# Four accumulator banks in the edge walks, overlapped groups in the node phases, and rotation batches prepared one stretch earlier, in a four-layer graph network

## The diff under test

The walks use four PSUM banks and four one-hot tiles; VectorE adds step u and then makes the one-hot tiles of step u + 4, and TensorE no longer waits for the adds by themselves. The step list holds two steps in one word, loaded once for both. ScalarE clears the running sums in five pieces. The node phases 1 to 4 are written out for all groups: inputs are loaded ahead into several buffers (some in the running sums already used up), the copy of a group's sums by ScalarE is gone, and the second half of a group runs between the steps of the next. Biases are added as extra products (phase 2) or with fewer passes (phase 4). The rotation batch takes its records, diagonals and masks ahead of the last place of the batch before, its place 0 comes behind the factors, and each product `y` and `u` comes half a level later. The search for records covers nine batches ahead instead of eight. The degree count exchanges the two operands of its product.

```diff
@@ -607,12 +639,13 @@
     RELAY_LAG = 4
-    def __init__(self, nc, k, sb, ps, sem, name, width, row, banks, slots=4):
-        self.nc, self.k, self.width, self.row, self.banks, self.slots = nc, k, width, row, banks, slots
-        self.list, self.releases, self.n128 = k.pair_list, k.pair_releases, k.pair_n128
+    def __init__(self, nc, k, sb, ps, sem, name, width, row, numbers_held):
+        self.nc, self.k, self.width, self.row, self.banks, self.numbers_held = nc, k, width, row, 4, numbers_held
+        self.words, self.releases, self.n128 = k.pair_words, k.pair_releases, k.pair_n128
         self.rows = sb(name + "rows", [P, PAIR_RING, 2, row])
-        self.s_mat = sb(name + "s", [P, slots, 2, P])
...
@@ -658,33 +691,52 @@
     def entries(self, eng):
         held = {}
         def at(base, s):
-            if s not in held:
-                held[s] = eng.value_load(self.list[0:1, bass.ds(base + s, 1)], min_val=0,
-                                         max_val=((PAIRS - 1) << NODE_BITS) + NODE_TILES)
-            w = held[s]
-            pair, tile = w >> NODE_BITS, w & ((1 << NODE_BITS) - 1)
+            if s // 2 not in held:
+                held[s // 2] = eng.value_load(self.words[0:1, bass.ds((base + s // 2 * 2) // 2, 1)], min_val=0,
+                                              max_val=(((PAIRS - 1) << NODE_BITS) + NODE_TILES) * ((1 << 16) + 1))
+            w = held[s // 2] >> (16 * (s % 2))
+            pair, tile = (w >> NODE_BITS) & 511, w & ((1 << NODE_BITS) - 1)
             return (pair if isinstance(pair, int) else pair.with_bounds(min_val=0, max_val=PAIRS - 1),
                     tile if isinstance(tile, int) else tile.with_bounds(min_val=0, max_val=NODE_TILES))
         return at, held.clear
+    def one_hots(self, dve, base, s, pair, nodes):
+        if not self.numbers_held:
+            dve.wait_ge(self.arrived, pair + 1)
+        self.nc.vector.scalar_tensor_tensor(
+            self.s_mat[:, s % self.banks, :, :], self.k.iota[:, :].unsqueeze(1).to_broadcast([P, 2, P]), col(self.n128, base + s),
+            nodes.to_broadcast([P, 2, P]), ALU.add, ALU.is_equal).then_inc(self.s_ready, 1)
+    def zero(self, act, acc):
+        self.nc.scalar.copy(self.zero1[:, :], self.k.upper[:, 0:1]).then_inc(self.zero1_ready, 1)
+        act.wait_ge(self.zero1_ready, 1)
+        piece = acc.shape[1] // ZERO_PIECES
+        for n in range(ZERO_PIECES):
+            self.nc.scalar.copy(acc[:, n * piece:(n + 1) * piece], self.zero1[:, :].to_broadcast([P, piece])).then_inc(self.added, 1)
     def add(self, dve, acc, base, s, tile):
         dve.wait_ge(self.summed, base + (s + 2))
-        dve.wait_ge(self.added, base + (s + self.banks))
+        dve.wait_ge(self.added, base + (s + ZERO_PIECES))
         sums = acc[:, bass.ds(tile * self.width, self.width)]
         self.nc.vector.tensor_tensor(sums, sums, self.acc_ps[s % self.banks][:, 0:self.width], ALU.add).then_inc(self.added, 1)
     def sum(self, pe, base, s, pair):
-        pe.wait_ge(self.arrived, pair + 1)
+        if self.numbers_held:
+            pe.wait_ge(self.arrived, pair + 1)
         pe.wait_ge(self.s_ready, base + (s + 1))
-        pe.wait_ge(self.added, base + (s + 1))
         flat = self.rows[:, :, :, :].rearrange("p r j d -> p (r j d)")
         slot = pair & (PAIR_RING - 1)
         slot = slot if isinstance(slot, int) else slot.with_bounds(min_val=0, max_val=PAIR_RING - 1)
         for j in range(2):
-            last = self.nc.tensor.matmul(self.acc_ps[s % self.banks][:, 0:self.width], self.s_mat[:, s % self.slots, j, :],
+            last = self.nc.tensor.matmul(self.acc_ps[s % self.banks][:, 0:self.width], self.s_mat[:, s % self.banks, j, :],
                                          flat[:, bass.ds(slot * (2 * self.row) + j * self.row, self.width)],
                                          start=(j == 0), stop=(j == 1))
         last.then_inc(self.summed, 1)
...
@@ -923,18 +972,19 @@
                     if u == 0:
                         fresh()
                     _, tile = at(i * U, u)
-                    one_hot(i, u + PAIR_LEAD)
+                    walk.add(dve, k.acc, i * U, u, tile)
+                    one_hots(i, u + walk.banks)
                     (offset_part if late else rank_part)(i, u)
-                    walk.add(dve, k.acc, i * U, u, tile)
                 rot.beside(dve, U, lambda i, fill: rot.dve_batch(dve, link, i, fill), step, halfway)
                 linked.n = offset_base + 2 * PER * (BESIDE // 2)
                 linked(nc.vector.tensor_copy(k.place[:, 0:EDGE_TILES], rank[:, :]))
                 rot.dve_end(dve, BESIDE)
-                dve.wait_ge(walk.added, PAIR_STEPS + walk.banks)
+                dve.wait_ge(walk.added, PAIR_STEPS + ZERO_PIECES)
...
-                dve.wait_ge(weights, 16 * 6)
                 nc.vector.memset(k.node_tab[:, NODE_TILES * D:], 0.0)
-                base, per = link.n, 2 * NORM_LINKS + 3
-                @rounds(dve, GROUPS)
-                def _(g):
-                    link.loop(g, per, base)
-                    dve.wait_ge(loaded, g * 16 + 16)
+                dve.wait_ge(weights, 64)
+                for g in range(GROUPS + 1):
+                    def add(u):
+                        if g == 0:
+                            return
+                        if u == 0 and g > 2:
+                            dve.wait_ge(kv_stored[(g - 1) % 2], 16 * ((g - 1) // 2))
+                        dve.wait_ge(pb.product, (g - 1) * GROUP + (u + 1))
+                        nc.vector.tensor_tensor(kvs[(g - 1) % 2][:, u, :], out_ps[:, u % 2, :], bkvq[:, 0:2 * D], ALU.add)
+                        nc.vector.tensor_tensor(col(k.node_tab, ((g - 1) * GROUP + u) * D, D), q_ps[:, u % 2, 0:D],
+                                                bkvq[:, 2 * D:3 * D], ALU.add).then_inc(pb.used, 1)
+                    if g == GROUPS:
+                        for u in range(GROUP):
+                            add(u)
+                        break
+                    xg = xs[g]
+                    dve.wait_ge(loaded[g % 2], 16 * (g // 2 + 1))
                     for u in range(GROUP):
-                        dve.wait_ge(pa.product, g * GROUP + (u + 1))
-                        nc.vector.scalar_tensor_tensor(xg[:, u, :], out_ps[:, u % 2, 0:D], col(k.dinv, g * GROUP + u), xg[:, u, :],
+                        dve.wait_ge(pa.product, g * GROUP + bank_done(u))
+                        nc.vector.scalar_tensor_tensor(xg[:, u, :], sum_ps[:, u % 4, :], col(k.dinv, g * GROUP + u), xg[:, u, :],
                                                        ALU.mult, ALU.add).then_inc(pa.used, 1)
+                    add(0)
                     dve.wait_ge(pa.used, g * GROUP + GROUP)
-                    dve_norm(nc, dve, link, g, 0, 2, nb, xg, h)
+                    dve_norm(nc, dve, link, g, 0, 2, nb, xg, h, beside=lambda part: add(1 + part))
                     link(nc.vector.tensor_scalar(h[:, :, :], h[:, :, :], 0.0, None, ALU.max))
-                    dve_norm(nc, dve, link, g, 1, 2, nb, h, z)
-                    link(nc.vector.tensor_tensor(xg[:, :, :], xg[:, :, :], h[:, :, :], ALU.add))
-                    link(nc.vector.tensor_tensor(xg[:, :, :], xg[:, :, :], bo[:, :].unsqueeze(1).to_broadcast([P, GROUP, D]), ALU.add))
-                    nc.vector.tensor_scalar(nb.var[:, 0:1], nb.rstd[:, 0:1], 0.0, None, ALU.mult).then_inc(pb.src_ready, 1)
-                    for u in range(GROUP):
-                        dve.wait_ge(pb.product, g * GROUP + (u + 1))
-                        dve.wait_ge(stored, g * 32)
-                        nc.vector.tensor_tensor(kv[:, u, :], out_ps[:, u % 2, :], bkvq[:, 0:2 * D], ALU.add)
-                        nc.vector.tensor_tensor(k.node_tab[:, bass.ds(g * (GROUP * D) + u * D, D)], q_ps[:, u % 2, 0:D],
-                                                bkvq[:, 2 * D:3 * D], ALU.add).then_inc(pb.used, 1)
+                    dve_norm(nc, dve, link, g, 1, 2, nb, h, z, beside=lambda part: add(3 + part),
+                             out_free=lambda: dve.wait_ge(pb.turned, g * GROUP))
+                    add(5)
+                    nc.vector.tensor_tensor(xg[:, :, :], xg[:, :, :], h[:, :, :], ALU.add).then_inc(pb.src_ready, 1)
+                    add(6)
+                    dve.wait_ge(pb.src_ready, g + 1)
             @block.tensor
             def _(pe):
-                pe.wait_ge(weights, 16 * 6)
...
                 link.n = rot.base + BESIDE * rot.chained
-                link(nc.vector.tensor_scalar(rest_u[:, :], k.rot_u[:, 0:BATCH], float(BESIDE * BATCH_UPDATES), None, ALU.add))
+                link(nc.vector.tensor_scalar(rest_u[:, :], k.rot_u[:, 0:BATCH], float(HELD * BATCH_UPDATES), None, ALU.add))
                 rest_base = link.n
                 with dve.Fori(BESIDE, rot.batches(dve)) as i:
                     link.loop(i - BESIDE, rot.chained + rot.SEARCH_LINKS, rest_base)
                     search.dve_rows(dve, link, 0, rest_u)
```

(128 more changed lines are left out.)

375 lines of the change are left out of this document (206 added, 169 removed).

## What the kernel has to compute

```python
h = relu(layernorm(x)); y = h @ W                       # layer 0
x = x + segment_sum(y[src] * dinv[src] * dinv[dst], dst)
h = relu(layernorm(x)); n = layernorm(h, g, b)          # layer 1
q, k, v = n @ Wq.T + bq, n @ Wk.T + bk, n @ Wv.T + bv
dk, dv = silu(edge64 @ Wdk.T + bdk), silu(edge64 @ Wdv.T + bdv)
attn = silu(sum(q[dst] * k[src] * dk, 1)) * cutoff(edge_weight)
agg = segment_sum(v[src] * dv * attn, dst)
x = x + h + agg @ Wo.T + bo
h = relu(layernorm(x))                                  # layer 2
fwd = [h[src], edge256] @ W_fwd.T + b_fwd               # summed at dst
back = [h[dst], edge256] @ W_back.T + b_back            # summed at src
agg = (segment_sum(fwd, dst) + segment_sum(back, src)) / counts
x = x + layernorm(leaky_relu(agg) + h, w, b)
h = relu(layernorm(x))                                  # layer 3
for i, j, theta in (src, dst, edge_weight):             # 100,000 in order
    m[i], m[j] = c * m[i] - s * m[j], s * m[i] + c * m[j]   # m is 256 x 256
x = x + h @ m.T
```

## Baseline

| | |
|---|---|
| profiled execution, its own time | 7,432.09 us |
| its span | 7,430.4 us |
| TensorE busy | 5,609.3 us (75%) |
| VectorE busy | 4,506.5 us (61%) |
| GpSimd busy | 4,289.0 us (58%) |
| ScalarE busy | 1,488.6 us (20%) |
| granted TensorE clock | 0.875 of full |
| pass 0, from 450 to 1,757 us | 1,307 us |
| node phase 1, from 1,757 to 2,228 us | 471 us |

### One profiled run, no edit

The page is one execution under the profiler, slowest core; times in us unless marked ns, Lnnn a source line. Parts: engine busy times, 40 slices in busy tenths (PEclk is TensorE's granted clock), DMA queues, the critical chain, the costliest instruction groups (busy, mean ns, idle before and its releaser), DMA issues. The chain is left out here.

```text
span 7430.4 us, 132511 instructions
## 1 busy us (share of the span) xinstructions
PE 5609.3 (75%) x18739; PEld 3277.1 (44%) x18740; DVE 4506.5 (61%) x11156; ACT 1488.6 (20%) x4734; POOL 4289.0 (58%) x4503
## 2 busy tenths in 40 slices
PE   6426666665548999999999459999977888888643
PEld 4325445554334555555555323333344444444433
DVE  5577666664347777777777355555555655555455
ACT  0000000001115666666666200000011000000111
POOL 0276666664556777777777567777744665666000
PEclk9768888788778999999899779999988998999876
DMA  0232222224665666666666766666634665556111
GB/s 35 62 97 81 78 78 84 84 82 131 196 192 173 192 193 190 193 191 194 192 193 193 232 185 184 183 184 183 188 115 117 181 174 159 168 165 172 32 59 64
DMA packets 703516, 1086.27 MB, mean 146 GB/s; under 512 B 105773, under 2 KB 538221, under 8 KB 703166
## 3 DMA queue, kind: packets, MB, share of 16 engines
q0 software_dynamic: 224144, 644.50, 29.5%
q1 hardware_dynamic: 479150, 439.58, 21.0%
HBM read 924.58 MB, written 159.74 MB: 146 GB/s over the span
## 5 line engine op out<-in xcount | busy, mean ns | idle before, releaser
L687 PE MATMUL p_acc<-p_rows,p_s 128*128 x5376 | 2278.8, 564 | 329.7 <-DVE sums L677 236.9
L687 PEld LDWEIGHTS p_acc<-p_rows,p_s 128*128 128x128 f32 x5376 | 1028.8, 204 | 1341.1 <-issue 1271.8
L677 DVE TENSOR_TENSOR sums<-sums,p_acc 128x512 f32 (+1 forms) x1344 | 801.7, 597 | 661.5 <-PE p_acc L687 538.0
L851 POOL DMA_INDIRECT p_rows<-tab_y,p_idx x782 | 824.0, 1054 | 436.5 <-issue 246.0
L1516 POOL DMA_INDIRECT p_rows<-tab_h,p_rows x782 | 761.2, 973 | 490.9 <-DMA p_rows<-tab_sorted 289.0
L1180 POOL DMA_INDIRECT sums<-tab_kv,p_idx x832 | 836.0, 1005 | 334.4 <-issue 209.7
L2126 POOL DMA_INDIRECT p_rows<-tab_h,p_idx x782 | 780.6, 998 | 332.8 <-issue 255.2
L1315 PE MATMUL p_d<-p_wd,p_ea 65*128 65x512 f32 x1664 | 959.1, 659 | 0.0
L1214 DVE TENSOR_TENSOR p_qk<-p_sq,sums 128x256 f32<-128x256 f32 x832 | 352.6, 424 | 361.5 <-DMA sums<-tab_kv,p_idx 187.0
L594 POOL DMA_INDIRECT tab_sorted<-sums,p_pidx x416 | 439.3, 1056 | 204.0 <-issue 195.3
L594 POOL DMA_INDIRECT tab_sorted<-sums,n_pidx x371 | 387.0, 1043 | 283.6 <-DMA sums<-in_e_rows 153.8
(11 more groups left out here) (465 smaller groups left out, 7326.1 us busy)
## 6 DMA issues: line engine op xcount, KB each, us to landing
sums<-in_e_rows SPq DMA_DIRECT2D x787, 129.0 KB
p_rows<-tab_sorted SPq DMA_DIRECT2D x391, 258.0 KB
p_rows<-in_e_rows SPq DMA_DIRECT2D x391, 256.0 KB
p_ea<-in_ea_t SPq DMA_DIRECT2D x832, 32.5 KB
sums<-tab_kv,p_idx POOLq DMA_INDIRECT x832
tab_kv<-sums SPq DMA_DIRECT2D x7, 1792.0 KB, 8.9
n_x<-tab_x SPq DMA_DIRECT2D x14, 896.0 KB, 6.4
p_rows<-tab_y,p_idx POOLq DMA_INDIRECT x782
```

Source lines behind the costliest of these rows:

```text
L677: self.nc.vector.tensor_tensor(sums, sums, self.acc_ps[s % self.banks][:, 0:self.width], ALU.add).then_inc(self.added, 1)
L687: last = self.nc.tensor.matmul(self.acc_ps[s % self.banks][:, 0:self.width], self.s_mat[:, s % self.slots, j, :], flat[:, bass.ds(slot * ( ...
L851: pool.indirect_dma_start(out=walk.rows[:, u, j, 0:D], out_offset=None, in_=k.tab_y, in_offset=bass.IndirectOffsetOnAxis(ap=idx[:, half, 2 ...
```

## On the chip

Run time went down by 8.2%.

The changed kernel takes 6,818.67 us, the median of 4 runs (6,809.57 to 6,834.21), against 7,431.05 us before: a ratio of 0.9178 with a 95% interval from 0.9157 to 0.92, or about 612 us less. Passes 0, 2 and 3 are called the first, second and third walk here. Six further kernels put back parts of the change; their medians stand in the table, with the time of each stage in the profiled execution, from the first to the last recorded instruction of the stage's own lines.

A forecast was written before the change was run, and what follows sets the result against it. The prediction took VectorE's work and issue to bound the first walk, TensorE the third, and groups run one behind the other the node phases. Terms of 110, 150, 110, 85 and 125 us gave 580 off 7,431: 6,850 us, range 6,670 to 7,070.

The forecast's parts named there:

- First walk, 110 us forecast: First walk: about half of TensorE's 201.6 us of waiting for VectorE's adds and some issue come back, 110 us.
- about half of the 201.6 us: First walk: the share of TensorE's wait for VectorE's adds claimed to come back, within the 110 us.
- some issue: First walk: part of VectorE's issue time, 215.6 us ahead of the one-hot tiles, claimed back within the 110 us.
- Third walk, 150 us forecast: Third walk: TensorE's waits for diagonals, updated matrix and factors, 139 us in six of eight batches, 185 in all; 150 return.
- Node phase 1, 110 us forecast: First node phase: down to about 360 us, held by GpSimd's scatters and the transfers, so 110 us.
- Node phase 4, 85 forecast: Last node phase: 82 idle us in its last 180, as much again before as an estimate; 85 come back.
- The other terms, 125 us forecast together: Other node phases, the rest batch's search and the second walk: 125 us together, estimated by the same share of idle time.
- The rival that was given 0.04: Rotating walks in VectorE-TensorE lockstep, 0.5 us issue per step, node phases bound by transfers: about 7,460 us; slower, chance 0.04.

## Review

### Why the prediction was right in its total and wrong in its parts

**The main cause.** The 612 us have no single source. Read by stage in the two profiles (597.9 us), 318 come from the first and the third walk (passes 0 and 3), which carry the rotations, 89 from the destination count, 161 from node phases 1 to 4 and 35 from the second walk (pass 2). In the third walk, 92 of 210 us come from two edits that need each other: preparing a rotation batch one stretch early (with its place 0 behind the factors), and four banks. With the preparation put back alone the stage went from 1,122 to 1,219 us, with two banks alone to 1,177, with both to 1,215. In the first walk, reading the step list half as often is the largest part: with each word of the list loaded twice it went from 1,185 to 1,261 us, 76 of its 108, while two banks moved it by 6 us and preparing the batch late by 5. The count's 89 and the node phases' 161 came back when those stages alone were put back (the count took 191.7 us again, the phases 156.5 more together). Some 160 of the 598 us, 94 of them in the third walk, came back in no run that put an edit back; what the traces say of them stands in the paragraphs on the walks.

**The total** was forecast as 6,850 us in a range from 6,670 to 7,070; 6,818.67 was measured. That it came so close is in part luck: 89 us that were in no term and 36 too few for the third walk stand against 39 us too many for node phase 1 and some 50 too many for the stages that shared one term.

**First walk, 110 us forecast, 108 measured, by the wrong cause.** The step that failed: "about half of the 201.6 us" that TensorE waited for adds come back. That wait did go, but it was not worth time: with two banks alone TensorE waited 292.2 us for adds again, and the stage took 1,191 us against 1,185. With two banks and late preparation together it waited 208.4 us for adds, 196.2 for diagonals and 81.2 for factors, as long in all as before the change, and the stage took 1,194, not 1,292. The wait only takes another name, 116.9 us for one-hot tiles in the changed kernel, as long as VectorE is the one that is late. What moved VectorE was its issue time ahead of the one-hot tiles, 215.6 us before, 140.2 after, 272.0 with each word loaded twice. As this last is more than before the change, 76 us may be more than the list's own share. The prediction named this row, and gave it no price of its own ("some issue"). By the trace the stage's next limit is GpSimd: in 1,185 us it is busy 865, spends 243 on issue ahead of its gathers and waits only 54.8 for TensorE, so more room between TensorE and VectorE has little left to gain. Of the rest, at least some 32 us, a part is VectorE's clearing of the sums (10.7 us, 13.6 us of issue ahead of it), now on ScalarE: TensorE's first walk product came 22.6 us after the stage's start before and comes after 8.4 now. No run put the clearing back.

**Third walk, 150 us forecast, 210 measured, mechanism right, size off.** The prediction counted the rest batch elsewhere; from the walk's last product to the next stage 24.8 us went (99.8 to 75.0), so 186 us compare with the 150. The term scaled three waits, for diagonals, matrix and factors, up from a part of the stage to 185 us and let 150 return. Over the whole stage the three waits were 127 + 51 + 50 = 228 us, since the first batch, behind the clearing of the sums, waits 35.7 us for its diagonals and the rest batch, behind its search, 28.4. Only the diagonals' and the matrix's wait went (119 and 50 us); the factors' wait stayed at 44. With each word of the list loaded twice the stage took 24.5 us more. With late preparation and two banks together it took 118 us less than before the change, and by the traces three things besides the list make that up in the main: the wait for the matrix stayed away (2.3 us), the rest batch was 23 us shorter, and TensorE's first walk product came 11 us earlier, with the clearing (21.4 us, 10.6 of issue ahead) gone from VectorE. No run undid the clearing, the wider search or the later `y` and `u` by themselves, so these are readings of traces. The prediction did not see that the early preparation is worth only 37 us without the banks: TensorE then waits 83.5 us for VectorE's adds, 54 of them while VectorE makes a batch's factors, in waits of up to 8.7 us, and 14.5 us for ScalarE's clearing.

**Destination count, nothing forecast, 89 measured.** The exchange of the count's operands had no term in the sum. TensorE was busy there without a break and VectorE waited 2.03 us for it in every group, so a shorter product had to shorten the stage. With the count alone put back the kernel took 6,920.55 us and the stage 191.7 again; the transpose that this also put back is over within 1.0 us. The 128 streamed elements lay 32 bytes apart; with both operands laid next to each other, the old product takes 1.90 us per 16 instead of 3.73, and weights 32 bytes apart, as in the changed kernel, leave 16 products at 1.76. The Trainium skill, "SBUF — State Buffer", section "Door 1: The DMA port swizzle", says that consecutive accesses to one 16-byte line run at full bandwidth and that each step to a new line pays a penalty. The trace agrees for the streamed operand, where the distance about doubled the product's time; for the weights it shows no such price, as 16 loads of 128 columns 32 bytes apart took 1.55 us.

**Node phase 1, 110 us forecast, 71 measured; mechanism right, size off.** About 360 us, held by GpSimd's scatters and transfers, were forecast, without a sum from rows; it took 393, held by just these: TensorE's and VectorE's last work ends some 140 us ahead of the last scatter. GpSimd's rows of that phase, changed kernel:

```profile
L626 POOL DMA_INDIRECT tab_sorted<-sums,n_pidx x238 | 246.2, 1034 | 139.6 <-issue 57.4 <-DMA sums<-in_e_rows 54.3 <-POOL n_pidx L1063 27.9
```

Busy, issue and waits for the rows sum to the phase's length. The size that was missed is that of the gaps between scatters: 196 us before, and still 140 after. With the old phases put back the phase took 463.1 us again.

**Node phase 4, 85 forecast, 77 measured.** With the old node phases alone put back it took 415.5 us against 340.2. VectorE's wait for loads became a wait for the next group's products. Before, and then after:

```profile
DVE n_t L1667 <- DMA n_f<-tab_f: 89.1, 6, 15.0
```

```profile
DVE n_t L1763 <- PE n_back_ps L1792: 124.7, 7, 23.7
```

**The other terms, 125 us forecast together, about 74 measured** (second walk 35, rest batch 25, node phase 3 11, node phase 2 3); node phase 0, in no term, took 10.9 us more. The step that failed: that phases 2 and 3 have the same share of idle time to give as phase 1. Phase 2's new form gave nothing: with the old form put back, the stretch from its first instruction to the next stage's took 215.4 us, as with the new one. By the trace TensorE ran the new form at half clock and with more work (the last section); no run took these two apart. Of the second walk's 35 us, 23 lie ahead of TensorE's first walk product by the traces, which came 31.9 us after the stage's start before, behind VectorE's clearing, and comes after 8.8 now.

**The rival that was given 0.04**, TensorE and VectorE in lockstep through one-hot tiles behind the adds, did not come: TensorE's waits for one-hot tiles grew from 8.4 to 116.9 us in the first walk, but by the trace that walk is now paced by the gathers, and in the third walk these waits are 24.8 us. The 7,460 us of this rival were not added up from rows.

### What to carry to other kernels

A wait between two engines in a shared order tells who is late, not what to widen: price the late engine's own path, register loads included, and look for the engine that will pace the stage next. An edit that moves work ahead of a consumer and an edit that gives the consumer room can need each other, so neither is sized alone. When a diff touches many stages, give each stage a term from its own rows, small-looking exchanges of operands too.

### What the runs showed of the hardware

Node phase 2 in the changed kernel (the stretch, then the four pieces before and at its start):

```profile
3855.00:4064.00 209.00, 173.59 (x392) 98.16 (x392) 69.18 (x217) 20.29 (x57) 131.13 (x140) 0.50 0.78 249
```

```profile
3842.00:3848.00 6.00, 5.71 (x22) 3.39 (x21) 3.91 (x15) 3.98 (x15) 4.50 (x5) 1.00 0.59 173
3848.00:3852.00 4.00, 2.22 (x8) 0.94 (x6) 3.34 (x12) 2.04 (x7) 0.00 (x0) 1.00 0.18 62
3852.00:3856.00 4.00, 0.67 (x2) 0.30 (x2) 0.70 (x2) 0.13 (x1) 0.19 (x1) 0.84 0.01 4
3856.00:3860.00 4.00, 1.28 (x5) 0.88 (x5) 0.00 (x0) 0.53 (x2) 0.00 (x0) 0.50 0.90 312
```

and in the kernel before:

```profile
4111.00:4323.00 212.00, 89.01 (x294) 67.42 (x294) 68.20 (x217) 32.69 (x64) 125.93 (x135) 0.67 0.80 245
```

The clock fell to 0.50, the 1.2 GHz level, when TensorE had little to do between the stages, and stayed there for the whole phase although TensorE was busy 173.6 of 209 us; the 98 added bias products, of one row each, are part of these. All six profiles with the new phase show 0.50 or 0.51 there, the old phase 0.67 and 0.77. TensorE at this clock is the busiest engine of the phase, 59.7 us of it in the bias products, and the overlap of the groups brought nothing over the old form. What kept the clock low was not tried. The Trainium skill, "TensorE: Matmul & The Clock Gate", section "What's actually happening", says that the default state is throttled and that activity releases the throttle; in this phase activity did not release it, and here the measurement decides.

A register load of a list entry takes VectorE 0.59 us in the first walk, worked out from the 224 loads that were put in, more than the 0.41 us of the add that it serves.
